# Attention's diagonal tiles cut to the queries from the key tile's first on

**Profile.** One profiled execution on the slowest core, in us unless ns is written; L12 is line 12 of the kernel. 1 busy time (PEld: TensorE's weight loads), 2 busy tenths in 40 slices (PEclk: granted clock), 3 DMA queues, 4 the chain that ended last, 5 costly groups with the idle time before them and its releaser, 6 DMA issues.

```text
span 3197.7 us, 34362 instructions
## 1 busy us (share of the span) xinstructions
PE 2823.3 (88%) x12944; PEld 2068.0 (65%) x12984; DVE 1498.5 (47%) x2352; ACT 1372.4 (43%) x2469; POOL 572.7 (18%) x651
## 2 busy tenths in 40 slices
PE   5999789699899979969989997996998999799698
PEld 4765377578676537747767653774876765387577
DVE  2456433733255643373325564347342456424734
ACT  2334544444233454435423345544452334544444
POOL 1100021520111001061011000106111100110611
PEclk8999899899999989979999998997998999899899
DMA  2000000000000000000000000000000000000001
GB/s 58 1 1 1 1 1 1 1 1 27 27 1 1 1 1 1 1 1 1 27 27 1 1 1 1 1 1 1 1 27 28 1 1 1 1 1 1 1 1 40
DMA packets 43473, 22.74 MB, mean 7 GB/s; under 512 B 4768, under 2 KB 43296, under 8 KB 43296
## 3 DMA queue, kind: packets, MB, share of 16 engines
q1 hardware_dynamic: 43296, 20.39, 2.3%
HBM read 11.99 MB, written 8.39 MB: 6 GB/s over the span
## 4 chain that ended last, share of the span: by engine, by line
PE 73%; DVE 14%; ACT 5%; issue 3%; POOL 3%; SPq 1%; another core or an unknown queue 0%; DMA 0%; POOLq 0%; DVEq 0%; ACTq 0%
PE psum L298 19%; PE psum L299 18%; PE psum L300 18%; PE psum L415 5%; PE psum L431 4%; PE psum L391 3%; PE psum L551 2%; DVE mpart L1058 2%; PE psum L305 1%; ACT prob L795 1%; ACT kop L748 1%; DVE kop L1099 1%; DVE kop L991 1%; DVE rden L1069 1%; DVE prob L1174 1%
## 5 line engine op out<-in xcount | busy, mean ns | idle before, releaser
L991 DVE TENSOR_TENSOR kop<-res,kop 128x1024 fp32r<-128x1024 f32 x256 | 313.6, 1225 | 824.9 <-ACT kop L748 824.9
L795 ACT ACTIVATE prob<-psum 128x512 f32<-128x512 f32 x576 | 334.3, 597 | 501.0 <-PE psum L415 339.4
L1058 DVE TENSOR_REDUCE mpart<-psum 128x1 f32<-128x512 f32 (+2 forms) x576 | 359.9, 637 | 360.4 <-PE psum L391 359.0
L748 ACT ACTIVATE kop<-res 128x1024 fp32r<-128x1024 f32 x256 | 271.4, 1060 | 380.5 <-PE psum L300 379.3
L298 PE MATMUL psum<-kop,planes 128*128 128x512 f32 x1024 | 412.9, 403 | 10.4 <-issue 10.4
L300 PE MATMUL psum<-kop,planes 128*128 128x512 f32 x1024 | 406.5, 397 | 0.0
L299 PE MATMUL psum<-kop,planes 128*128 128x512 f32 x1024 | 405.9, 396 | 0.0
L298 PE MATMUL psum<-planes 128*128 128x512 f32 x640 | 266.4, 416 | 59.4 <-POOL planes L1255 30.4
L739 ACT ACTIVATE res<-psum 128x1024 f32<-128x1024 f32 x192 | 196.7, 1024 | 234.3 <-PE psum L300 221.2
L415 PE MATMUL psum<-qop,kop 128*128 128x512 f32 x576 | 252.5, 449 | 16.6 <-ACT prob L795 13.3
L299 PE MATMUL psum<-planes 128*128 128x512 f32 x640 | 257.7, 403 | 0.0
(11 more groups left out here) (230 smaller groups left out, 4629.9 us busy)
## 6 DMA issues: line engine op xcount, KB each, us to landing
xin<-in_x SPq DMA_DIRECT2D x36, 256.0 KB, 3.8
out_x<-prob SPq DMA_DIRECT2D x32, 256.0 KB, 2.8
prob<-in_L_conv_W SPq DMA_DIRECT2D x1, 1152.0 KB, 7.4
res<-in_L_conv_W SPq DMA_DIRECT2D x1, 576.0 KB, 4.5
res<-in_L_conv_W SPq DMA_DIRECT2D x4, 64.0 KB
res<-in_L_conv_Wq SPq DMA_DIRECT2D x4, 2.0 KB
res<-in_L_conv_Wk SPq DMA_DIRECT2D x4, 2.0 KB
bias<-in_L_conv_bq SPq DMA_DIRECT2D x4, 0.0 KB
```

Source lines behind the costliest of these rows:

```text
L748: a(Ph[:, j % 2], pexp[:, j % 2], ACT.Copy).then_inc(S["ph_ready"], 1)
L795: a(prob[:, e % 8], psum[:, bT + j % 2, :], ACT.Exp).then_inc(S["exp_done"], 1)
L991: tt(Pl[:, j % 2], pexp[:, j % 2], Ph[:, j % 2].bitcast(F32), ALU.subtract).then_inc(S["pl_ready"], 1)
L1058: nc.vector.tensor_reduce(mpart[:, t, kc:kc + 1], psum[:, bS + n % 2, 0:width], AX.X, ALU.max).then_inc(S["s_drained"], 1)
```

**Old kernel.**

| what | value |
|---|---|
| time, median of 3 runs (lowest to highest) | 3197.7 us (3196.3 to 3198.87) |
| span of the profiled execution | 3197.7 us |
| TensorE busy | 2823.3 us (88%) |
| VectorE busy | 1498.5 us (47%) |
| ScalarE busy | 1372.4 us (43%) |
| chain that ended last | TensorE 73%, VectorE 14%, ScalarE 5%, issue 3% |
| in that chain | exponents (L415) 5%, values (L431) 4%, exponentials (L795) 1% |
| weight load of a convolution (L298), mean | 189 ns |
| weight load of the mask matmul (L419), median | 96 ns |
| granted TensorE clock, 300 to 340 us and 332 to 352 us | 0.83, 1.00 |

**Task.**

```python
c1 = conv_same(elu(x), W1, b1); c2 = conv_same(c1, W2, b2)
a, b = split(c2, 2, axis=-1);   c3 = a * sigmoid(b)
f = c3.reshape(B, N, C)                      # N = 64 * 64
q, k, v = f @ Wq + bq, f @ Wk + bk, f @ Wv + bv
dot = einsum('bnd,bmd->bnm', q, k) / scale
mask = tril(ones((N, N)), -1)
dot = dot - (1.0 - mask) * 1e10
dot = dot - max(dot, axis=-1, keepdims=True)
e = exp(dot) * mask
probs = e / (sum(e, axis=-1, keepdims=True) + 1e-10)
atten = einsum('bnm,bmd->bnd', probs, v)
c3 = c3 + (tile(atten, (1, 1, 8)).reshape(B, H, W, -1) @ W3 + b3)
return x + c3
# then: a spatial self-attention, a gated per-position layer with a layer norm, a second spatial self-attention
```

**Change tried.** For chunks from 1 on, a diagonal key tile's exponents, exponentials and values start at that tile's first query: 512, 384, 256 and 128 columns for the four tiles. The mask matmul covers the 128 columns of the tile itself. In chunk 0, exponents, exponentials and values stay at 512 columns, and the mask covers 128, 256, 384 and 512. Nothing else is changed.

```diff
+def first_query(c, j):
+
+    return max(0, j - TILES * c) * P if c >= 1 else 0
...
-                last = mm(psum[:, bank, :], kop[:, j * P:(j + 1) * P], qop[:, c % 3, :], start=True, stop=not diag)
+                lo = first_query(c, j)
+                last = mm(psum[:, bank, lo:CHUNK], kop[:, j * P:(j + 1) * P], qop[:, c % 3, lo:CHUNK], start=True, stop=not diag)
                 if diag:
                     r = j - TILES * c
-                    o = (TILES - 1 - r) * P
-                    last = mm(psum[:, bank, :], identb[:], mask_k[:, o:o + CHUNK], start=False, stop=True)
+                    masked = slice(lo, (r + 1) * P)
+                    last = mm(psum[:, bank, masked], identb[:], mask_k[:, 3 * P + lo - r * P:4 * P], start=False, stop=True)
...
-                    last = mm(psum[q * G32:(q + 1) * G32, bP, :], vaug[:, j, :], prob[:, (exp_base(c) + j) % 8, :],
+                    lo = first_query(c, j)
+                    last = mm(psum[q * G32:(q + 1) * G32, bP, lo:CHUNK], vaug[:, j, :], prob[:, (exp_base(c) + j) % 8, lo:CHUNK],
                               start=g == 0, stop=g == c, tile_position=(0, q * G32))
...
-                                a(prob[:, e % 8], psum[:, bT + j % 2, :], ACT.Exp).then_inc(S["exp_done"], 1)
+                                lo = first_query(ce, j)
+                                a(prob[:, e % 8, lo:CHUNK], psum[:, bT + j % 2, lo:CHUNK], ACT.Exp).then_inc(S["exp_done"], 1)
```

**Estimate beforehand.** TensorE bounds convolution stages, ScalarE the ends of those without. Per batch: chunks 1 to 3 0.35 us each, 4 and 5 0.4, 6 and 7 0.6: 3.05, or 12 in four batches, rounded to 11: 3187 us, range 3180 to 3194.

**Effect.** New time over old: 0.9973, so close to no change.

| | before | after |
|---|---|---|
| median of 17 runs each | 3201.38 us (3193.99 to 3204.18) | 3192.08 us (3182.18 to 3198.02) |
| ratio, 95% interval | | 0.9973 [0.9965, 0.9981] |
| span of the profiled execution | 3197.7 us | 3180.3 us |
| TensorE, ScalarE busy | 2823.3, 1372.4 us | 2801.5, 1355.3 us |

The kernel became faster by 9.3 us in the median, 0.27%. The profiled execution of after is the fastest of its 17, so the 17.4 us between the two spans are not the measure.

A forecast was written before the change was run, and what follows sets the result against it.

The forecast's parts named there:

- The exponents' term: TensorE, diagonal tiles of 384, 256 and 128 columns, scaled from the 0.24 us slot: save 0.06, 0.12, 0.18 us, 0.36 in all.
- The masks' term: TensorE, diagonal masks: save some 0.04 us each, because the next instruction's 0.19 us weight load must fit behind a shorter mask.
- The give-back: At the next wait for VectorE some saved slots are given back, so 12 us in four batches was rounded to 11.
- The values: Diagonal value matmuls save nothing: four overlap, finishing in 1.07 us together, and the first stays full width.
- The last stages: Chunks 4 and 5, partly paced by VectorE's maxima: 0.4 us each; 6 and 7, last two exponentials 0.58 us shorter: 0.6 each.
- The forecast's way to slower, the granted clock: Less dense TensorE work drops the clock once more per batch: up to 6.8 us each, about 3213 us; slower: chance 0.04.

**Why the prediction was right.**

A stage is here the stretch from one row-maximum spread (L305) to the next; stage s holds the diagonal of chunk s-2. Stages 3 to 7 have convolutions beside it, 8 and 9 have none.

- **The main cause of the gain.** On the diagonal the matmuls that fill the exponents and add the mask take less of TensorE's queue. Without this part, with exponentials and values cut alone, stages 3 and 4 kept the 32.66 and 36.30 us of the kernel before (32.67 and 36.32); with it, and with the exponentials at full width, they took 32.16 and 35.83, as with the whole change (32.14 and 35.84). In total this part alone gave a ratio of 0.9964 [0.9950, 0.9978], exponentials and values alone 0.9988 [0.9980, 0.9997], the values alone 0.9995 [0.9986, 1.0005]. The whole change gave 0.9973 [0.9965, 0.9981], and 0.9952 [0.9937, 0.9967] when it was measured once more.

- **The total came near, in part by luck.** Forecast were 11 us less, at 3187 us; measured were 9.3 us less in the median, at 3192.08 us. Of the 5 us between these times 3.7 are the starting point, 3197.7 us from three runs and 3201.38 from 17. The 11 us came from 3.05 us a batch, which was too little: taken at like clocks, stage by stage, the change is worth some 4.3 us a batch, an estimate from 0.24, 0.52, 0.46, 0.32 and 1.02 us for stages 2, 3, 4, 6 and 9 at the full clock, 0.85 for stage 5 at 0.96, and 0.87 for stages 7 and 8 together, whose clocks vary (the means are 79.11 us in four batches before and 78.24 after). Four batches would make 17 us. Less than that shows in the medians. Stages that fall to the lower clock take part of it, which the sum left out; how much they take in the mean stays open. The two errors go against each other.

- **The exponents' term held.** Columns times the full-width slot of 0.24 us was to give 0.36 us for a diagonal. In stage 4 of the first batch the starts from exponents to mask lie 0.18, 0.23 and 0.06 us apart for 384, 256 and 128 columns, where they lay 0.24, 0.34 (behind a value matmul) and 0.24: 0.35 us. The Trainium skill, TensorE: Matmul & The Clock Gate, section Back-to-back issue gap, gives for an isolated matmul 2.5 ns plus the columns over 2.4 GHz, which would be 56 ns for 128 and 216 ns for 512; the trace agrees for the narrow one (0.06 us) and has 0.23 to 0.24 for the wide.

- **The masks' term was mis-sized.** They were to save 0.04 us each, because the following weight load, 0.19 us, had to fit behind them. In the same stage, from a diagonal tile's exponents to the second matmul behind its mask, 0.69, 0.70, 0.80 and, for the last tile, 1.37 us (194.43 to 195.80) became 0.59, 0.54, 0.58 and 1.09 (193.85 to 194.94): 0.76 us altogether. Less the exponents' 0.35 that leaves 0.41 for four masks, 0.10 each, so a mask's slot went from 0.23 to 0.13 us. A floor there is, since masks of 256 columns took the same slot to 0.01 us, but it lies under the 0.19 us of the load behind it. How the two fit together the trace does not settle: it stamps the mask and that load with the same start. Chunk 0's narrower masks, which the sum left out, brought another 0.24 us a batch (28.55 to 28.31 us for its stage at the full clock).

- **The give-back was larger than reckoned, which hid that.** Of the 0.76 us, stages 3 and 4 kept 0.5. The two steps cancel in part, so the 0.35 us that was forecast for them came near. What counts is what lies ahead of the last hand-over to VectorE. Near the end of stage 4 it takes the maximum of a score tile whose matmul stands between the third and the fourth diagonal tile; from there on VectorE works through its queue to the row maxima for which TensorE waits. These are the rows of that hand-over, before and after; the stages begin at 162.58 and 162.46 us:

```profile
193.57 0.69 DVE L1058 TENSOR_REDUCE mpart<-psum 128x1 f32<-128x512 f32 x1 [4.00 <-PE psum L391]
192.97 0.69 DVE L1066 TENSOR_REDUCE mpart<-psum 128x1 f32<-128x512 f32 x1 [3.80 <-PE psum L396]
```

  Counted from the stage's start it comes 0.48 us earlier, which is what the first three tiles save (0.10, 0.16 and 0.22), and the stage ends 0.48 us earlier in this batch. The fourth tile's 0.28 us came back as idle time: from 2.01 to 2.30 us. Moving the row maxima forward in VectorE's queue shortened stage 3 by 1.16 us in the kernel before, which shows whose queue it is.

- **Stage 5 gained more, by another way.** With the lower clock on both sides it took 0.71 to 0.95 us less, where 0.35 was forecast. There VectorE waited for ScalarE, which converted the convolution's output only behind the last exponential. The rows are of the timeline at the end of a stage 5, in the second batch. In the kernel before, VectorE's row has 0.64 us of such a wait; in the kernel after (second block), the exponential takes 0.28 us instead of 0.60, behind a shorter fill, and the wait is gone:

```profile
1023.90 0.60 ACT L795 ACTIVATE prob<-psum 128x512 f32<-128x512 f32 x1 [0.93 <-PE psum L419]
...
1025.11 0.75 DVE L915 SCALAR_TENSOR_TENSOR planes<-psum,bias,planes 128x512 fp32r<-128x512 f32 x1 [0.64 <-ACT planes L704]
```

```profile
1023.45 0.28 ACT L803 ACTIVATE prob<-psum 128x128 f32<-128x128 f32 x1 [0.86 <-PE psum L425]
...
1024.61 0.75 DVE L923 SCALAR_TENSOR_TENSOR planes<-psum,bias,planes 128x512 fp32r<-128x512 f32 x1
```

  Most of it is the fill's. With the exponentials at full width and the rest of the change in place no such wait is listed and the stage took 39.08 us, against 38.97 to 39.02 with the whole change; with exponentials and values cut alone a wait of 0.32 us was left. With VectorE reordered and the full clock on both sides, the change took stage 5 from 37.85 to 37.01 us, 0.84 less.

- **The values were rightly put at nothing.** With them cut alone stages 3 and 4 took 32.67 and 36.32 us against 32.66 and 36.30 before. The Trainium skill, TensorEngine Tiling (Array Packing), section Key Properties, says that different tiles can load weights and multiply in parallel; this trace agrees, with eight records ending within 1.04 to 1.07 us whether three of the four matmuls are cut or not.

- **The last stages.** For chunk 7 0.6 us was forecast, all from the exponentials; its stage went from 30.40 to 29.38 us. TensorE's part (exponents, masks and values) alone took 0.50 off it; the exponentials took 0.35 alone and 0.52 on top of that, so they stay under the 0.6, and TensorE's part, put at nothing there, is half of the gain. For chunk 4 0.4 was forecast and its stage gave 0.32 (36.55 to 36.23). Chunks 5 and 6 were to gain 1.0 us together and gained 0.87 in the mean of four batches, with the lower clock now beginning a stage earlier.

- **The forecast's way to slower, the granted clock, was the right kind of risk, at a smaller size.** It was reckoned at up to 6.8 us a batch. In a second profile of the changed kernel two batches of four ran stage 4 at 37.3 instead of 35.8 us, with the clock at 0.96 instead of 1.00: 1.5 us each. None of twelve stages 4 fell so in the profiles of the three kernels whose exponents are at full width (the kernel before, the values alone, exponentials and values alone); with narrower exponents, VectorE's old order and no added matmuls four of sixteen did, each behind a stage 2 that had fallen too. The idle time that the change adds may be the link: at the end of stage 6 it grew from 0.69 to 1.11 us, and stage 7 behind it, at the full clock in three of four batches before, ran at 0.95 to 0.98 in all eight of the changed kernel's. That is suggested by these profiles, not shown. The longer rest of the program (2066.5 and 2069.0 us against 2062.0) is not put down to the change: with the values cut alone, which shortened no stage, it was 2071.2.

**What to carry to other kernels.**

Cut a matmul by columns where its queue sets the pace, and ask what the stage's end waits for: slots saved behind the last hand-over to another engine come back as idle time. Compare the stretches that the change touches, at like clocks, before the totals: here two profiles of the changed kernel differ by 10.7 us, about what the change is worth. Where an engine waits at every stage's end, the order in the queue that it waits for can be worth more than the work that is cut: two short VectorE steps moved forward gave 0.9949, the cut diagonal 0.9973 or 0.9952, both 0.9913.

**What the runs showed of the hardware that was not expected.**

- Unaltered executions of the changed kernel took between 3177.7 and 3198.02 us. Stage 3, at the full clock, took 32.11 to 32.16 us in all its records of two profiles; what differed between these was how long the granted clock stayed at its lower level (1.2 of 2.4 GHz) in stages 2, 4, 7, 8 and 9 and in the layers behind the attention.
- Filling idle time with matmuls that nobody reads took the lower clock out of stage 5 (0.96 to 1.00, 38.97 to 37.61 us), but gained no time over the change that could be measured. Its five runs lay within 1.3 us; with the earlier maxima as well they lay 5.9 apart.
- A 128-column bf16 matmul between matmuls with 0.19 us weight loads took a slot of some 0.13 us, less than the load that follows it; one of 256 columns took the same to 0.01 us, one of 384 columns some 0.06 more and one of 512 some 0.10 more.
